# The state-space scan moved into the experts' loop, its skip term as a diagonal product on TensorE

## The diff under test

`stage_ssm`, `ssm_chunks` and `ssm_output` are gone. One running position p over all 128 pairs and on past them (to 164) replaces the loop over groups, and four tables say which side items and which follow-up works TensorE, ScalarE, VectorE and GpSimd do at each p. The scan runs one tile at a time, sequence 0 and then 1: `prepare` (segment sums, token-major transposes, mix) and `finish` (carry through the state, product inside the tile, gate). Tiles 0 to 11 and the outputs of tiles 0 to 7 stand in the loop; group 3's projection, tiles 12 to 15 and the outputs of tiles 8 to 15 stand behind it. Banks 6 and 7 hold the items in the loop, all eight afterwards. The silu's last step moves from GpSimd (two instructions) to VectorE (one), except for the last gate. The square roots of the layer's norms move from ScalarE to GpSimd as powers of -0.5. `SKIP_BY_PE = 0` makes the skip term D*x a product with a diagonal matrix, added in PSUM to the product inside the tile, for all tiles; GpSimd's two instructions for it fall away. ScalarE's copy of the convolution's tile is dropped.

```diff
+    def pool_power(self, pool, minus_half):
+        pool.wait_ge(self.var_ready, 2)
+        pool.tensor_tensor(self.rstd[:], self.var[:], minus_half[:, 0:self.tiles], ALU.pow).then_inc(self.rstd_ready, 1)
...
+        OUTS = ((0, 4), (4, 8), (8, 12), (12, 14), (14, 16))
+        SKIP_BY_PE = 0
...
+        def item(p, kind, n, part=0, wait=1):
+
+            while len(PE_AT.get(p, ())) == 2:
+                p += 1
+            put(PE_AT, p, kind, n, part)
+            if kind in ("w", "u", "conv", "z", "sums", "seg", "tok", "yT"):
+                put(ACT_AT, p + wait, "take", (kind, n, part))
+            else:
+                name = {"dt": "raw", "carry": "carried", "intra": "finish_y", "wo": "w_out", "out": "add_out"}[kind]
+                put(DVE_AT, p + wait, name, n)
+            return p
...
+        def prepare(j, p):
+
+            p = item(p, "seg", j)
+            if j in (*range(1, 11), 13, 14):
+                put(ACT_AT, p + 1, "triangles", j + 1)
+            p = item(p + 1, "tok", j)
+            put(DVE_AT, p + 2, "mixes", j)
+            put(POOL_AT, p + 2, "inputs", j)
+
+        def finish(j, p):
+
+            item(p, "carry", j)
+            p = item(p + 1, "intra", j)
+            put(POOL_AT, p + 2, "gates", j)
...
+        prepare(0, 83)
+        prepare(1, 85)
+        for j in range(7):
+            finish(j, 87 + 4 * j)
+            prepare(j + 2, 89 + 4 * j)
+        finish(7, 115)
+        for j in (8, 9, 10):
+            prepare(j + 1, 117 + 4 * (j - 8))
+            finish(j, 119 + 4 * (j - 8))
+        item(96, "wo", 0)
+        put(DVE_AT, 74, "diagonals", 0)
+        project(2, 1, 97)
+        output(0, 106)
+        output(1, 121)
...
+        finish(11, 130)
+        item(133, "u", 3)
...
+        prepare(15, 151)
+        finish(14, 153)
...
+        finish(15, 155)
+        item(157, "yT", 3)
+        item(159, "out", 3)
...
+                def carry(j, part, bank):
+                    pe.wait_ge(state_zero, BATCH)
+                    pe.wait_ge(state_ready, 2 * j)
+                    pe.wait_ge(dtx_ready, 2 * j + 2)
+                    pe.matmul(ps[:, bank, 0:C_INNER], t.conv[:, 3, j * P:(j + 1) * P],
+                              state[j // SEQ_TILES][:].rearrange("p h e -> p (h e)"), start=True, stop=True)
+                    return pe.matmul(ps[:, bank, C_INNER:], tok[j % 2][:, 2 * P:3 * P],
+                                     dtx_end[j % 2][:].rearrange("p h e -> p (h e)"), start=True, stop=True)
+
+                def intra(j, part, bank):
+                    pe.wait_ge(mix_ready, j + 1)
+                    for h in range(C_HEADS):
+                        mm = pe.matmul(ps[:, bank, h * C_HEAD:(h + 1) * C_HEAD], mix[j % 2][:, h, :], dtx[j % 2][:, h, :],
+                                       start=True, stop=j < SKIP_BY_PE)
+                        if j >= SKIP_BY_PE:
+                            if h == 0:
+                                pe.wait_ge(diag_ready, 2)
+                            half = slice(h % 2 * C_HEAD, (h % 2 + 1) * C_HEAD)
+                            mm = pe.matmul(ps[:, bank, h * C_HEAD:(h + 1) * C_HEAD], t.conv[:, h // 2, j * P:(j + 1) * P],
+                                           skip_diag[:, h // 2, half], start=False, stop=True)
+                    return mm
...
-                for grp in range(GROUPS):
-                    for k in range(PAIRS + B_AHEAD):
-                        if k < PAIRS:
-                            up(grp, k)
-                        if k >= B_AHEAD:
-                            down(grp, k - B_AHEAD)
...
-                        if (grp, k) in SLOTS:
-                            side(SLOTS[grp, k])
...
+                for p in range(LAST):
+                    if p < SLOTS:
+                        up(*divmod(p, PAIRS))
+                    if B_AHEAD <= p < SLOTS + B_AHEAD:
+                        down(*divmod(p - B_AHEAD, PAIRS))
+                    if p in beside:
+                        work, n = beside[p]
+                        work(n)
+                    for item in PE_AT.get(p, ()):
+                        side(item)
...
+                    elif kind == "seg":
+                        if n >= 2:
+                            act.wait_ge(side_ready, SIDE_AT["intra", n - 2, 0] + 1)
+                        act.activation(mix[n % 2][:].rearrange("p h k -> p (h k)"), src, ACT.Exp).then_inc(copied, 1)
+                    elif kind == "tok":
+                        if n >= 2:
+                            act.wait_ge(side_ready, SIDE_AT["carry", n - 2, 0] + 1)
+                            act.wait_ge(mix_ready, n - 1)
...
+                        act.activation(tok[n % 2][:], src, ACT.Copy).then_inc(copied, 1)
...
+                for p in range(LAST):
+                    for name, arg in ACT_AT.get(p, ()):
+                        works[name](arg)
+                    if p < SLOTS:
+                        grp, k = divmod(p, PAIRS)
...
                         act.activation(hidden[:, k % 4, :], ps[:, k % 4, :], ACT.Gelu_apprx_tanh,
                                        bias=b1[:, e, c:c + 1]).then_inc(gelu_done[k % 4], 1)
...
+                def silu(k):
+                    half_x, width = half_input(k)
+                    dve.wait_ge(tanh_done, k + 1)
+                    dve.scalar_tensor_tensor(half_x, th[:, k % 2, 0:width], 1.0, half_x, ALU.add, ALU.mult).then_inc(silu_done, 1)
```

More of the change, by code:

```diff
@@ L852, in stage_moe @@
[L852 to L862, removed]
+        SLOTS = GROUPS * PAIRS
@@ new lines, in stage_moe @@
+        DT_TILES = (range(0, 8), range(8, 12), range(12, 16))
+        DT_SET = [k for k, tiles in enumerate(DT_TILES) for _ in tiles]
+        SILUS = [("conv", c, 0, SEQ) for c in range(C_CONV_CHUNKS)] + [("gate", 0, 0, 0), ("gate", 4, 0, 0)]
+        SILUS += [("conv", c, 2 * BANK, BANK) for c in range(C_CONV_CHUNKS)] + [("gate", 8, 0, 0)]
+        SILUS += [("conv", c, 3 * BANK, BANK) for c in range(C_CONV_CHUNKS)]
+        TOKEN_SILU = [3] * 8 + [9] * 4 + [14] * 4
+        GATE_SILU = [4] * 4 + [5] * 4 + [10] * 4
@@ new lines, in stage_moe @@
+        put(DVE_AT, 62, "stats", 0)
+        put(DVE_AT, 66, "stats", 1)
+        put(DVE_AT, 67, "apply", 0)
+        put(POOL_AT, 66, "u_power", 0)
+        item(65, "w", 0)
+        item(66, "w", 1)
+        put(ACT_AT, 68, "rate", 0)
+        item(69, "u", 0)
+        item(69, "u", 1)
+        item(70, "dt", 0)
+        for n in range(2):
+            for c in range(C_CONV_CHUNKS):
+                item(71 + 4 * n + c, "conv", n, c)
+                put(DVE_AT, 72 + 4 * n + c, "convolve", 4 * n + c)
@@ new lines, in stage_moe @@
+        put(ACT_AT, 71, "step_exp", 0)
+        put(DVE_AT, 72, "softplus", 0)
+        item(75, "sums", 0)
+        for k in range(4):
+            item(78 + k, "z", k // 2, k % 2)
+        for k in range(4):
+            put(ACT_AT, 79 + k, "hyper", k)
+            put(DVE_AT, 80 + k, "silu", k)
+        put(ACT_AT, 85, "hyper", 4)
+        put(DVE_AT, 86, "silu", 4)
+        put(ACT_AT, 87, "hyper", 5)
+        put(DVE_AT, 88, "silu", 5)
+        put(ACT_AT, 77, "triangles", 0)
+        put(ACT_AT, 79, "triangles", 1)
@@ new lines, in prepare, with project @@
+        def prepare(j, p):
[9 more added lines that the diff above has]
+            put(POOL_AT, p + 2, "gates", j)
+        def project(n, k, p):
+            put(DVE_AT, p + 1, "stats", n)
+            put(POOL_AT, p, "u_power", k)
+            put(DVE_AT, p + 1, "apply", k)
+            p = item(p + 3, "u", n)
+            at = item(p + 1, "dt", k)
+            put(ACT_AT, at + 1, "step_exp", k)
+            for c in range(C_CONV_CHUNKS):
+                p = item(p + 1 + c // 2, "conv", n, c)
+                put(DVE_AT, p + 1, "convolve", 4 * n + c)
+                put(ACT_AT, p + 3, "hyper", 5 * k + 1 + c)
+                put(DVE_AT, p + 4, "silu", 5 * k + 1 + c)
+                if c == 0:
+                    put(DVE_AT, at + 4, "softplus", k)
+            item(at + 7, "sums", k)
+            item(p + 1, "z", n, 0)
+            p = item(p + 1, "z", n, 1)
+            put(ACT_AT, p + 3, "hyper", 5 * k + 5)
+            put(DVE_AT, p + 4, "silu", 5 * k + 5)
@@ new lines, in stage_moe @@
+        item(96, "wo", 0)
[3 more added lines that the diff above has]
+        output(1, 121)
+        put(DVE_AT, 130, "stats", 3)
+        put(POOL_AT, 129, "u_power", 2)
+        put(DVE_AT, 130, "apply", 2)
+        finish(11, 130)
+        item(133, "u", 3)
+        item(134, "dt", 2)
+        put(ACT_AT, 136, "step_exp", 2)
+        for c in range(C_CONV_CHUNKS):
+            item(135 + c, "conv", 3, c)
+            put(DVE_AT, 136 + c, "convolve", 12 + c)
+            if c:
+                put(DVE_AT, 136 + c, "silu", 10 + c)
@@ new lines, in stage_moe @@
+        put(DVE_AT, 136, "softplus", 2)
+        item(138, "z", 3, 0)
+        item(139, "z", 3, 1)
+        put(ACT_AT, 140, "last_hyper", 0)
+        item(139, "sums", 2)
```

(243 more changed lines are left out.)

611 lines of the change are left out of this document (201 added, 410 removed).

## What the kernel has to compute

```python
# experts (x normalized before): every token passes all 8 experts
h  = gelu(einsum('td,edf->etf', x, W1) + b1[:, None, :])
eo = einsum('etf,efd->etd', h, W2) + b2[:, None, :]
x  = x + einsum('te,etd->td', w, eo)          # w: gate weights, many zero
# state-space layer (u = layernorm(x))
zxbcdt = einsum('bld,ed->ble', u, W_in)       # z 256, xBC 512, dt 4 columns
xBC = silu(causal_depthwise_conv(xBC, conv_w, conv_b))
dt  = softplus(dt + dt_bias)
h_t = h_{t-1} * exp(dt*A) + dt*x_t (outer) B_t;  y_t = h_t . C_t     # 4 heads of 64, state 128
y = (y + D * x) * silu(z)
y = y * rsqrt(mean(y*y) + 1e-5) * norm_w
x = x + einsum('ble,de->bld', y, W_out)
```

## The kernel as it stood

| | us |
|---|---|
| median of 3 runs (range) | 1186.51 (1185.11 to 1186.64) |
| the profiled execution | 1185.85 |
| its span in the trace | 1184.1 |
| TensorE busy in the span | 971.3 (82%) |
| VectorE busy | 748.3 (63%) |
| ScalarE busy | 628.3 (53%) |
| GpSimd busy | 393.7 (33%) |

### Profiler output for the unedited kernel

The page is one execution under the profiler, slowest core; times in us unless marked ns, Lnnn a source line. Parts: engine busy times, 40 slices in busy tenths (PEclk is TensorE's granted clock), DMA queues, the critical chain, the costliest instruction groups (busy, mean ns, idle before and its releaser), DMA issues. The chain is left out here.

```text
span 1184.1 us, 20991 instructions
## 1 busy us (share of the span) xinstructions
PE 971.3 (82%) x7890; PEld 627.8 (53%) x7890; DVE 748.3 (63%) x1305; ACT 628.3 (53%) x936; POOL 393.7 (33%) x429
## 2 busy tenths in 40 slices
PE   5547888888699999999845864789897987989887
PEld 4212333332277767777535764356676553666655
DVE  3868888873232212256565875689985657998753
ACT  2304766768554334656446723666564347756432
POOL 0011322332200000019242880375681135667402
PEclk8957999999889999999966987899999899999979
DMA  4331110002300000000000001111111100121101
GB/s 143 110 104 29 40 39 9 2 2 79 85 1 1 1 1 1 1 1 1 1 0 1 0 5 62 37 24 40 37 38 37 59 1 19 29 48 38 29 1 36
DMA packets 29009, 35.22 MB, mean 30 GB/s; under 512 B 9839, under 2 KB 19183, under 8 KB 28655
## 3 DMA queue, kind: packets, MB, share of 16 engines
q1 hardware_dynamic: 26836, 29.78, 9.3%
q10 hardware_dynamic: 2080, 4.19, 1.2%
HBM read 21.58 MB, written 4.19 MB: 22 GB/s over the span
## 5 line engine op out<-in xcount | busy, mean ns | idle before, releaser
L646 ACT ACTIVATE hd_probs<-hd_ring 128x1024 f32<-128x1024 f32 (+1 forms) x192 | 148.1, 814 | 86.4 <-PE hd_ring L579 84.3
L1004 PEld LDWEIGHTS moe_ps<-early_moe_w,moe_hidden 128*128 128x128 f32 x1024 | 133.1, 192 | 57.6 <-issue 55.9
L1154 ACT ACTIVATE moe_hidden<-moe_ps,moe_b 128x512 f32<-128x512 f32 x128 | 87.2, 686 | 119.7 <-PE moe_ps L993 119.5
L1242 DVE SCALAR_TENSOR_TENSOR all_x<-moe_ps,moe_weight,all_x 128x128 f32<-128x128 f32 x128 | 36.0, 344 | 160.5 <-PE moe_ps L1004 160.5
L1004 PE MATMUL moe_ps<-early_moe_w,moe_hidden 128*128 128x128 f32 x1024 | 133.8, 275 | 0.0
L993 PE MATMUL moe_ps<-moe_xT,early_moe_w 128*128 128x512 f32 x256 | 132.1, 602 | 0.0
L1915 POOL TENSOR_TENSOR la_turned<-la_qk,loc_turn 128x512 f32<-128x512 f32 x64 | 102.3, 1621 | 69.9 <-PE la_A L1989 64.5
L664 DVE TENSOR_REDUCE hd_block_max<-hd_ring 128x2 f32<-128x1024 f32 x96 | 115.8, 1218 | 15.1 <-PE hd_ring L558 8.1
L898 POOL TENSOR_SCALAR moe_th<-moe_th 128x1024 f32<-128x1024 f32 (+1 forms) x12 | 29.3, 2439 | 249.6 <-ACT moe_th L1127 249.6
L558 PE MATMUL hd_ring<-att_ka,att_qa 48*128 48x512 bf16 (+3 forms) x384 | 66.4, 360 | 35.5 <-PEq L57 19.4
L528 POOL TENSOR_SCALAR_AFFINE_SELECT hd_probs<-hd_probs 128x256 f32<-128x256 f32 x128 | 50.6, 405 | 134.4 <-ACT hd_probs L646 133.2
(11 more groups left out here) (335 smaller groups left out, 2115.8 us busy)
## 6 DMA issues: line engine op xcount, KB each, us to landing
la_v_before<-la_v SPq DMA_DIRECT2D x60, 130.0 KB, 2.3
att_parts<-prj_parts SPq DMA_DIRECT2D x24, 128.0 KB, 2.4
att_qa<-att_parts SPq DMA_DIRECT2D x96, 32.0 KB
early_moe_w<-L_ffn_W ACTq DMA_DIRECT2D x1, 2048.0 KB, 9.4
loc_turn<-c_local_turn SPq DMA_DIRECT2D x2, 1024.0 KB, 6.1
att_ka<-att_parts SPq DMA_DIRECT2D x16, 96.0 KB
loc_wqkv<-L_ffn_wqkv SPq DMA_DIRECT2D x6, 256.0 KB, 3.0
att_ka<-att_parts SPq DMA_DIRECT2D x16, 64.0 KB
```

The costliest lines, as they stand in the source:

```text
L646: act.activation(probs[:, n // 2 % A_PROBS, :, p, 0:w], ring[:, buf, :, 0:w], ACT.Exp).then_inc(free[buf], 1)
L1004: mm = pe.matmul(ps[:, EO + e % 2, tl * P:(tl + 1) * P], hidden[:, k % 4, tl * P:(tl + 1) * P], g.moe_w2[:, e, c, :], start=(c == 0 and tl ...
L1154: act.activation(hidden[:, k % 4, :], ps[:, k % 4, :], ACT.Gelu_apprx_tanh, bias=b1[:, e, c:c + 1]).then_inc(gelu_done[k % 4], 1)
```

## On the chip

Run time went down by 2.3%.

| | before | after |
|---|---|---|
| median (range), us | 1185.81 (1184.79 to 1186.64) | 1158.18 (1157.60 to 1158.56) |
| ratio, 95% interval | | 0.9767 (0.9750 to 0.9784) |
| profiled execution, its span | 1185.85, 1184.1 | 1158.49, 1156.7 |

Stretches of time of both kernels, cut at the experts' last add to x (588.0 before, 649.4 after) and at the state-space layer's last add (731.3 and 705.7). Before has its projection tail, scan and output as the last three rows, after its projection tail and then tiles 12 to 15 with the last outputs. Columns as in the earlier trace rows.

A forecast was written before the change was run, and what follows sets the result against it. TensorE was taken to bound the experts' loop; 80 us freed behind it less 67 paid in it gave 13 us, less 7 of waits about 6: 1180 us predicted, range 1162 to 1200.

The forecast's parts named there:

- The loop is bound by TensorE and pays for what moves in: Experts' loop: TensorE is busy 60.00 of 60 us, so product work moved in lengthens the loop one for one.
- The loop pays 67 us and 7 of waits: Experts' loop: 55 us for twelve tiles at 4.6, 12 for outputs, step sizes and decay sums, plus 7 allowed for waits.
- Behind the loop 61 us remain: Behind the loop, 141 us before: 29 for group 3's projection part, four tiles at about 6.5 each, 6 for the end.
- ScalarE's table loads could hold TensorE: In the loop, some 25 of 31 us of loads become TensorE waits, about 1198 us; chance of slower 0.33.
- What moves in is paid one for one: Experts' loop: each us of product work moved in lengthens it by one us, as TensorE is full there.

## Looking back

### Why the prediction was too small

The main cause of the 27.6 us: behind the experts' loop the projection tail, the scan and the output ran one after another, and TensorE waited in each of them. Now they are one stream, and most of it lies in the loop, where TensorE is the bound and a tile costs little more than TensorE's own time. In the scan and the output of the kernel before, TensorE's longest waits were these (us in total, times, longest; the second began in the projection tail):
```profile
PE ch_carry_ps L1496 <- POOL ch_dtx_end L1438: 10.8, 7, 3.3
PE ch_seg_ps L1478 <- ACT ch_strict L1520: 9.9, 1, 9.9
...
PE so_ps L1633 <- DVE so_w_outT L1658: 5.8, 1, 5.8
PE so_ps L1620 <- PEq L57: 4.1, 1, 4.1
```
With the whole scan and its outputs kept behind the loop, in the new stream, the kernel took 1169.2 us: 17 of the 27.6 us are there without one tile in the loop. The tiles' place in the loop gives the other 11 (1158.2 us).

The diagonal product costs the change about 5 us in the loop: with the skip term back on GpSimd for the loop's tiles the kernel took 1154.3 us beside 1159.4. Put alone into the kernel before it gives nothing (1189.9 beside 1186.0): TensorE's waits for GpSimd fell from 10.8 to 4.4 us, but its own work grew by 1.8 us an iteration. Behind the loop of the new stream it helps: with the skip term on GpSimd for all sixteen tiles the part behind the loop, with four of them, took 58.7 us for 56.3. The 17 us were measured with the diagonal product in all sixteen tiles, all behind the loop, and how much of them is owed to it was not tried.

Point by point:

- *The loop is bound by TensorE and pays for what moves in.* Right. Its added length, 61.4 us, is 58.6 us of added TensorE work and 2.8 us of idle time.
- *The loop pays 67 us and 7 of waits.* This step failed, by 13 us, and it is the largest miss. A tile was priced at 4.6 us: the durations of its instruction groups, 5.1 in sum, less an allowance for their overlap. From start to start it took 4.02 us in the loop, 7 us less for twelve tiles. The transposes and the B-C product were put at about 0.98 us and took 0.54, the carry at 1.18 and took 0.86, the inner and the diagonal product at 2.00 and took 1.73. A group's duration reaches past the start of the next group: the segments' row ends at 603.28 us and the next starts at 603.11. The two outputs, step sizes and decay sums, an estimate of 12 us, come to 10.4 (58.6 less twelve tiles). Waits were put at 7 us and were 2.8.
- *Behind the loop 61 us remain.* Too much by 6. From the norm's combine to the last add it took 54.6 us (651.1 to 705.6). The projection part came out as said (28.3 for 29). The four tiles and the last outputs took 26.3 for 32: TensorE was expected to run below full clock there for its waits, but it was busy 22.8 of 26.3 us at a granted clock of 0.94. It had been at 0.66 in the projection part, where it was busy half the time.
- *ScalarE's table loads could hold TensorE.* They did not. With Tanh in place of the segments' Exp, which leaves out 23 loads and gives other decays, the loop was 2.2 us shorter, and the kernel took 1157.1 us, the same within its interval.
- *What moves in is paid one for one.* Not in full: when the skip term of all tiles went back to GpSimd, TensorE was 9.0 us less busy in the loop and the loop 5.8 us shorter; 3.2 us came back as waits.

The two terms, the price of the loop and the time behind it, make 19 of the 21 us between forecast and measurement. The rest lies in the local stage, which the change does not touch (449.0 us in the profiled execution, 451.7 before, 446.1 to 450.2 in the other kernels tried).

Where the 17 us come from that the new stream saves with no tile in the loop, the traces show as follows. The projection part, from the loop's last add to the last silu, went from 39.2 to 29.6 us. VectorE's softplus stands in that chain; it took 8.8 us for 16 tiles before and 3.6 for 4 in the changed kernel. From there to the last add it went from 104.1 to 90.3 us: in the kernel before TensorE was busy 60.5 of 80.3 us in the scan and 15.5 of 22.6 in the output, at clocks of 0.86 and 0.73; in the merged stream it was busy 80.4 of 89.8 at 0.94, though it had the diagonal's work more. These 23.4 us, less 5.4 that the loop got longer, make 18.0 of the 18.5 us between the two spans (17 by the medians). It was not tried part by part: the silu's last step on VectorE, the powers on GpSimd, the dropped copy and the diagonal product are in it too.

The Trainium skill ("Perfetto Trace Analysis", Optimization Strategy) says that where the most-contended engine changes over time, "performance may be improved by interleaving those regimes". The runs agree that interleaving pays: scan and output in one stream went from 104.1 to 90.3 us, and their place in the loop brought 11. By busy time the engine changed only in the projection part (VectorE 27.4 of 40.4 us, TensorE 13.7); in the scan it was TensorE as in the loop (60.5 of 80.3, GpSimd 58.8), and what was filled was its idle time.

### What to carry to other kernels

Price work that moves under a saturated engine by the distance from one start to the next in a stream where that engine is full, not by the durations of its groups: in this case that is 4.02 us a tile, where the durations of the groups before add up to 5.1 and the forecast took 4.6. Before putting a stage under a loop, ask what it would gain by its own rearrangement: a merged stream behind the loop already had 17 of the 27.6 us. And once an engine is the bound, give it no work that an idle one can do: GpSimd, busy 32 of 315 us in the loop, could have kept the skip term of the loop's tiles, for 5 us more. Behind the loop, where TensorE was not full, the same product was worth about 2 us for four tiles.

### What the runs showed of the hardware

A float32 product of 128x128 weights with 64 columns took TensorE as long in a stream as one with 128: 16 instructions of the inner and the diagonal product in 1.73 us (0.108 us each), 8 of the segments in 0.89 (0.111). Halving the columns bought nothing. The Trainium skill ("TensorE: Matmul & The Clock Gate", LDWEIGHTS) has the time of a weight load set by its columns, P / 1.2 ns, which for 128 columns gives an estimate of 107 ns. The distances agree with that number, while a single load's row is 192 ns long, as the loads overlap; that the weight load is what sets the distance was not tried.

Tanh stands in one table set with the gelu (tanh form) as well as with Exp. In the changed kernel an Exp at 588.31 us is followed by a Tanh at 589.97, and a gelu at 596.26 by a Tanh at 596.85 and the next gelu at 601.59, with no load in between; with Tanh for Exp in the segments 23 of the loop's 37 loads were gone.
